# A chain of four graph layers in fp32: projections with the low-feature pass last, and another order of the jobs

### What is the reference?

```python
# layer 0: attention of 8 heads (head dim 32), adjacency as a factor, gate vectors
Q, K, V = x @ Wq + bq, x @ Wk + bk, x @ Wv + bv
s = Q_h @ K_h.T / sqrt(32) + a[:, None] + c[None, :] + b_g + log(adj + 1e-9)   # a, c = x @ w_g halves
x = softmax(s) @ V + x
# layer 1: one head, masked where adj == 0, then layer norm
q, k = x @ Wq + bq, x @ Wk + bk
attn = softmax(where(adj == 0, -1e18, q @ k.T / 16)), zero where masked
x = layernorm(x + (attn @ x) @ Wc) * gamma + beta
# layer 2: additive logits of two vectors
f = x @ fc_w.T + fc_b
m = f @ q_w.T + q_b + (f @ k_w.T + k_b).T + (1 - adj) * -1e9
x = softmax(where(m >= 0, m, 0.01 * m)) @ f + x
# layer 3: attention of 8 heads, adjacency as a factor, output projection, layer norm
s = Q_h @ K_h.T / sqrt(32) + log(clip(adj, 1e-8))
x = layernorm(x + (softmax(s) @ V) @ Wo.T + bo) * gamma + beta
```

### What does the change do?

Each projection's passes are put in the order high x high, high features x low weights, low features x high weights, and the waits for the parts are set ahead of the pass that reads them, not all ahead of the first one. In the last projection (`c_O`) the residual, transposed from `xT`, is added before the low-feature pass and not behind it. The list `ORDER` holds the same jobs in another order, and products stand in other banks. The number and the shapes of the computing instructions stay the same. The projections `b_y` and `b_f` are changed in the manner of `b_t`; they and the middle of the list are cut.

```diff
@@ ORDER @@
-    a_hi.0.0 a_hi.0.1 s_vec.0.3@0 w0_hi.0.0 p_scale.0.0 s_vec.0.1@1 a_lo.0.0 s_vecout.0.1 a_lo.0.1 w0_lo.0.0
-    a_V.0.1@1 w0_hi.0.1 a_V.0.0@2 a_vout.0.1 w0_hi.0.2 w0_lo.0.1 a_hi.1.1 a_lo.1.1 a_hi.1.0 w0_lo.0.2 a_Q.0.0@1
-    a_qout.0.0 a_Q.0.1@3 a_qout.0.1 a_vout.0.0 s_vecout.0.3 a_K.0.0@0 a_lo.1.0 a_K.0.1@1 w_hi.0.0 a_split.0.0
-    a_kout.0.1 a_V.1.0@2 a_kout.0.0 a_rows.0.0@3 a_hi.2.0 a_K.1.1@1 a_rowsout.0.0 a_kout.1.1 a_V.1.1@0 a_Q.1.1@3
-    w_lo.0.0 A_score.0.0 a_hi.2.1 A_score.0.1 a_vout.1.0 A_max.0.1 a_hi.3.0 a_qout.1.1 A_max.0.2 a_vout.1.1
...
-    C_mul.3.0 c_guess.1.0 c_centre.1.0 c_ohi.2.0 c_V.3.0@3 c_olo.2.0 C_mul.3.3 c_olo.2.1 c_zn.1.0 c_vout.3.0
-    C_out.3.1@2 C_out.3.0@3 C_div.3.1 C_div.3.0 c_O.2.0@0 c_ohi.3.1 c_olo.3.1 c_O.3.1@2 c_stats.2.0 c_centre.2.0
-    c_ohi.3.0 c_stats.3.1 c_guess.2.0 c_olo.3.0 c_O.3.0@3 c_zn.2.0 c_stats.3.0 c_guess.3.1 c_guess.3.0
-    c_centre.3.1 c_centre.3.0 c_zn.3.1 c_zn.3.0""".split()
+    p_scale.0.0 a_hi.0.0 a_hi.0.1 s_vec.0.1@1 a_lo.0.1 s_vecout.0.1 s_vec.0.3@1 w0_hi.0.0 w0_hi.0.1 s_vecout.0.3
+    w0_lo.0.0 w0_lo.0.1 a_lo.0.0 a_V.0.0@2 w0_hi.0.2 a_V.0.1@3 a_hi.1.1 w0_lo.0.2 a_Q.0.1@1 a_hi.1.0 a_vout.0.1
+    a_lo.1.0 a_qout.0.1 a_lo.1.1 a_vout.0.0 a_Q.0.0@0 a_K.0.0@3 a_Q.1.0@2 a_qout.0.0 a_split.0.0 a_kout.0.0 a_qout.1.0
+    a_K.0.1@1 a_rows.0.0@3 a_kout.0.1 a_hi.2.0 a_rowsout.0.0 a_V.1.0@0 A_score.0.0 A_score.0.1 A_max.0.2 a_K.1.1@2
+    a_hi.2.1 a_vout.1.0 A_exp.0.2 a_lo.2.1 a_lo.2.0 a_V.1.1@0 A_max.0.3 a_kout.1.1 a_Q.2.1@1 A_turn.0.2@3 a_vout.1.1
...
+    c_vout.3.0 C_mul.3.0 c_stats.1.0 c_guess.1.0 c_ohi.2.0 C_turn.3.3@0 C_mul.3.2 c_olo.2.0 C_turn.3.1@2 C_mul.3.3
+    c_centre.1.0 C_mul.3.1 C_out.3.1@1 c_zn.1.0 c_olo.2.1 C_div.3.1 C_out.3.0@0 c_ohi.3.1 C_div.3.0 c_olo.3.1
+    c_ohi.3.0 c_O.2.0@3 c_olo.3.0 c_O.3.1@2 c_stats.2.0 c_guess.2.0 c_stats.3.1 c_guess.3.1 c_O.3.0@0 c_centre.2.0
+    c_stats.3.0 c_zn.2.0 c_centre.3.1 c_guess.3.0 c_centre.3.0 c_zn.3.1 c_zn.3.0""".split()
@@ -719,23 +716,26 @@
                         gate.wait_ge(*end_of(taker, *before[1:]))
                 return ps_of[kind, q, n]
 
-            PASSES = [(k, i, j) for i, j in ((0, 1), (0, 0), (1, 0)) for k in range(C)]
-
-            def project_T(ps, w, c, src):
-                for k, i, j in PASSES:
-                    last = mm(ps[:, 0:G * P], w[i][:, k, c * P:(c + 1) * P], flat(src[j][:, k]),
-                              start=(k, i, j) == PASSES[0], stop=(k, i, j) == PASSES[-1])
+            HIGH, LOW_WEIGHT, LOW_FEATURE = (0, 0), (1, 0), (0, 1)
+            PASSES = (HIGH, LOW_WEIGHT, LOW_FEATURE)
+
+            def project_T(ps, w, c, src, needs):
+                for i, j in PASSES:
+                    needs(i, j)
+                    for k in range(C):
+                        last = mm(ps[:, 0:G * P], w[i][:, k, c * P:(c + 1) * P], flat(src[j][:, k]),
+                                  start=(i, j) == HIGH and k == 0, stop=(i, j) == LOW_FEATURE and k == C - 1)
                 return last
 
-            def project(ps, src, graphs, w, width, more=False):
+            def project(ps, src, graphs, w, width, needs, residual=None):
                 for n, g in enumerate(graphs):
-                    for k, i, j in PASSES:
-                        last = mm(ps[:, n * width:(n + 1) * width], src[j][:, k, g, :], w[i][:, k, 0:width],
-                                  start=(k, i, j) == PASSES[0], stop=(k, i, j) == PASSES[-1] and not more)
-                    if more:
+                    for i, j in PASSES:
+                        if residual and (i, j) == LOW_FEATURE:
+                            residual(ps[:, n * width:(n + 1) * width], g)
+                        needs(i, j, g)
                         for k in range(C):
-                            last = turn(ps[:, n * width + k * P:n * width + (k + 1) * P], more[:, k, g, :],
-                                        start=False, stop=k == C - 1)
+                            last = mm(ps[:, n * width:(n + 1) * width], src[j][:, k, g, :], w[i][:, k, 0:width],
+                                      start=(i, j) == HIGH and k == 0, stop=(i, j) == LOW_FEATURE and k == C - 1)
                 return last
 
             features = [[hiT[q], loT[q]] for q in range(GROUPS)]
@@ -745,14 +745,16 @@
                 ps = begin(kind, q, n) if bank is not None else None
                 if kind in ("a_V", "a_Q", "a_K"):
                     part = "VQK".index(kind[2])
-                    gate.wait_ge(*end_of("w0_hi", 0, part))
-                    gate.wait_ge(*end_of("w0_lo", 0, part))
-                    gate.wait_ge(*end_of("a_lo", q, 0))
-                    gate.wait_ge(*end_of("a_lo", q, 1))
+
+                    def needs(i, j, g=None):
+                        gate.wait_ge(*end_of("w0_lo" if i else "w0_hi", 0, part))
+                        for c in range(C):
+                            gate.wait_ge(*end_of("a_lo" if j else "a_hi", q, c))
+
                     if kind == "a_V":
-                        last = project(ps, features[q], [n], W0_split["V"], D + 2)
+                        last = project(ps, features[q], [n], W0_split["V"], D + 2, needs)
                     else:
-                        last = project_T(ps, W0_split[kind[2]], n, features[q])
+                        last = project_T(ps, W0_split[kind[2]], n, features[q], needs)
                 elif kind == "a_rows":
                     gate.wait_ge(*end_of("a_split", q))
                     for g in range(G):
@@ -805,16 +807,20 @@
                             last = mm(ps[lanes, C * P:(C + 1) * P], picks[:, c, :], tile_of[r][:, c, n, :],
                                       start=c == 0, stop=c == C - 1)
                 elif kind == "b_t":
-                    for g in range(G):
-                        gate.wait_ge(*end_of("b_lo", q, g))
-                        gate.wait_ge(*end_of("s_qkout", 0, g))
-                    last = project_T(ps, W1qk_split, n, features[q])
+                    def needs(i, j):
+                        for g in range(G):
+                            gate.wait_ge(*end_of("b_lo" if j else "b_hi", q, g))
+                            gate.wait_ge(*end_of("s_qkout", 0, g))
+
+                    last = project_T(ps, W1qk_split, n, features[q], needs)
...
                 elif kind == "b_S":
                     gate.wait_ge(*end_of("b_tout", q, 0))
                     gate.wait_ge(*end_of("b_tout", q, 1))
...
@@ -857,19 +865,26 @@
                         last = mm(by_graph(ps)[:, g], y[q][:, g, n * P:(n + 1) * P], probT[q][:, g, :],
                                   start=True, stop=True)
                 elif kind in ("c_Q", "c_K", "c_V"):
-                    gate.wait_ge(*end_of("c_lo", q, 0))
-                    gate.wait_ge(*end_of("c_lo", q, 1))
-                    gate.wait_ge(*end_of("w_lo", 0, LATE.index(f"W3{kind[2]}")))
+                    def needs(i, j, g=None):
+                        for c in range(C):
+                            gate.wait_ge(*end_of("c_lo" if j else "c_hi", q, c))
+                        gate.wait_ge(*end_of("w_lo" if i else "w_hi", 0, LATE.index(f"W3{kind[2]}")))
+
                     if kind == "c_V":
-                        last = project(ps, features[q], range(G), W3_split["V"], D)
+                        last = project(ps, features[q], range(G), W3_split["V"], D, needs)
                     else:
-                        last = project_T(ps, W3_split[kind[2]], n, features[q])
+                        last = project_T(ps, W3_split[kind[2]], n, features[q], needs)
                 elif kind == "c_O":
-                    for g in graphs_of(q, n):
-                        gate.wait_ge(*end_of("c_olo", q, g))
-                    gate.wait_ge(*end_of("c_bias", q))
-                    gate.wait_ge(*end_of("w_lo", 0, LATE.index("W3O")))
-                    last = project(ps, features[q], graphs_of(q, n), W3_split["O"], D, more=xT[q])
+                    def needs(i, j, g):
+                        gate.wait_ge(*end_of("c_olo" if j else "c_ohi", q, g))
+                        gate.wait_ge(*end_of("w_lo" if i else "w_hi", 0, LATE.index("W3O")))
+
+                    def residual(rows, g):
+                        gate.wait_ge(*end_of("c_bias", q))
+                        for k in range(C):
+                            turn(rows[:, k * P:(k + 1) * P], xT[q][:, k, g, :], start=False, stop=False)
+
+                    last = project(ps, features[q], graphs_of(q, n), W3_split["O"], D, needs, residual)
                 elif kind == "s_qk":
                     gate.wait_ge(w1_loaded, 16)
                     for k in range(C):
```

More of the change, by code:

```diff
@@ L44 @@
[L44 to L93, removed]
@@ new lines @@
+    w0_lo.0.0 w0_lo.0.1 a_lo.0.0 a_V.0.0@2 w0_hi.0.2 a_V.0.1@3 a_hi.1.1 w0_lo.0.2 a_Q.0.1@1 a_hi.1.0 a_vout.0.1
+    a_lo.1.0 a_qout.0.1 a_lo.1.1 a_vout.0.0 a_Q.0.0@0 a_K.0.0@3 a_Q.1.0@2 a_qout.0.0 a_split.0.0 a_kout.0.0 a_qout.1.0
```

(83 more changed lines are left out.)

### What does the profiler show before the change?

The page is one execution under the profiler, slowest core; times in us unless marked ns, Lnnn a source line. Parts: engine busy times, 40 slices in busy tenths (PEclk is TensorE's granted clock), DMA queues, the critical chain, the costliest instruction groups (busy, mean ns, idle before and its releaser), DMA issues.

```text
span 151.3 us, 4247 instructions; the slowest of 8 cores (148.5 to 151.3 us)
## 1 busy us (share of the span) xinstructions
PE 135.7 (90%) x1632; PEld 125.1 (83%) x1632; DVE 111.5 (74%) x299; ACT 102.7 (68%) x340; POOL 60.4 (40%) x100
## 2 busy tenths in 40 slices
...
## 3 DMA queue, kind: packets, MB, share of 16 engines
...
## 4 chain that ended last, share of the span: by engine, by line
PE 33%; DVE 31%; POOL 11%; DMA 8%; issue 5%; SPq 4%; ACT 4%; DVEq 0%; POOLq 0%
PE psum L705 26%; DMA xT<-xT_in 8%; PE psum L708 8%; SPq L286 4%; DVE pT L558 4%; DVE negmax L546 3%; POOL far L365 3%; DVE inverseT L574 3%; DVE row L633 2%; DVE row L641 2%; DVE outT L576 2%; POOL loT L334 2%; DVE stats L608 2%; DVE turned L571 1%; DVE row L629 1%
## 5 line engine op out<-in xcount | busy, mean ns | idle before, releaser
L461 ACT ACTIVATE expS<-psum,negmax 128x128 f32<-128x128 f32 x128 | 35.9, 399 | 6.7 <-DVE negmax L546 6.5
L546 DVE TENSOR_REDUCE negmax<-psum 128x4 f32<-128x512 f32 x32 | 20.6, 681 | 14.8 <-PE psum L705 14.8
L334 POOL TENSOR_TENSOR loT<-xT,hiT 128x256 fp32r<-128x256 f32 x24 | 17.8, 763 | 26.1 <-ACT hiT L413 26.1
L558 DVE SCALAR_TENSOR_TENSOR pT<-adjT,psum 128x512 f32<-128x512 f32 x32 | 21.1, 679 | 4.4 <-PE psum L708 4.3
L708 PE MATMUL psum<-ident,expS 128*128 128x128 f32 x128 | 18.1, 277 | 0.4 <-ACT expS L461 0.4
L387 POOL TENSOR_TENSOR loT<-outT,hiT 128x256 fp32r<-128x256 f32 x8 | 5.8, 736 | 25.2 <-ACT hiT L502 25.2
L708 PEld LDWEIGHTS psum<-ident,expS 128*128 128x128 f32 x128 | 14.0, 141 | 2.0 <-ACT expS L461 0.6
L413 ACT ACTIVATE hiT<-xT 128x256 fp32r<-128x256 f32 x24 | 9.8, 420 | 5.4 <-DMA xT<-xT_in 4.3
L362 POOL TENSOR_TENSOR xT<-xT,outT 128x256 f32<-128x256 f32 x8 | 5.8, 735 | 18.6 <-DVE outT L576 18.6
L705 PE MATMUL psum<-pT,v 128*32 128x128 f32 x256 | 10.1, 276 | 1.0 <-DVE pT L558 1.0
L705 PE MATMUL psum<-pT,picks 128*32 128x128 f32 x256 | 10.0, 273 | 0.0
...
## 6 DMA issues: line engine op xcount, KB each, us to landing
...
```

What stands on the lines that cost most here:

```text
L334: start(eng.tensor_tensor(loT[q][:, n], xT[q][:, n], hiT[q][:, n].bitcast(fp32), ALU.subtract))\
L461: last = start(act(expS[:, t % EXPS, m, :], tiles[:, n, m // G, m % G, :], ACT.Exp, bias=negmax[:, n, m:m + 1]))
L546: start(eng.reduce_max(negmax[:, n, :], tiles[:, n].rearrange("p c g j -> p (c g) j"), axis=AX.X, negate=True)).then_inc(done[kind], 1)
L558: start(eng.scalar_tensor_tensor(out=pT[:, t % OUTS].rearrange("p c g i -> p c (g i)"), in0=merged(adjT[q][:, :, :]), scalar=least, in1=ps ...
```

### How fast was the old version?

| what | before |
|---|---|
| time, median of 3 runs | 152.12 us (151.94 to 152.97) |
| span of the profiled execution, slowest core (core 4) | 151.3 us |
| spans of the 8 cores in it | 148.5 to 151.3 us |
| TensorE (PE) busy | 135.7 us, 90% |
| VectorE (DVE) busy | 111.5 us, 74% |
| ScalarE (ACT) busy | 102.7 us, 68% |
| GpSimd (POOL) busy | 60.4 us, 40% |
| chain that ended last | PE 33%, DVE 31%, POOL 11%, DMA 8%, issue 5% |

### What did the forecast say?

TensorE was taken to bound the kernel, with only its idle time able to go. Gains of 0.5 (start), 0.2 (end) and 1.0 us (new order) sum to 1.7 us, giving 150.4 us, range 148.4 to 152.8 us.

### Did it help?

Change in run time: -1.5%.

The changed kernel takes 150.10 us (median of 4 runs, 149.84 to 150.71) against 152.20 us before (4 runs, 151.94 to 152.97). The ratio is 0.9851, with a 95% interval of 0.9814 to 0.9888: 2.1 us less. In some executions, whatever the kernel, the cores of a die show a lower clock and the time is some per cent longer; the times, ratios and spans in this document leave those out.

What follows compares the result with a forecast made beforehand.

Steps and rivals of the forecast that it cites:

- TensorE's work is a floor, and only its idle time can go: Whole kernel: matmuls stay the same, so TensorE's busy 135.7 us stays; only its 15.6 us of idle time can shrink.
- The start, 0.5 us: At the start, TensorE's 1.2 us wait for the low value weights was to shrink by an estimated 0.5 us.
- The end, 0.2 us: Near the end, an earlier product mostly finds VectorE occupied; 0.2 us allowed of a 0.5 us wait for low features.
- The new list, 1.0 us: Where TensorE still idles, the new order uses looser waits to fill the equivalent of one more gap: 1.0 us, less certain.
- The risk of new gaps, three times 0.98 us: In full stretches, new order and banks hold TensorE back, e.g. for a bank or exponential: three 0.98 us gaps, giving 155.0 us.

### Why was the prediction right?

The forecast was 150.4 us, within 148.4 to 152.8, and the kernel took 150.1 us instead of 152.2. The number was right, but its sum was not: the gain of a typical core was larger than forecast, and a lower clock on some cores, which the forecast did not have, took back a good part of it. That the two came out near the forecast is luck.

**The main cause.** The change makes each projection wait for the low part only ahead of the pass that reads it, and gives the jobs a new order. The time fell because TensorE, which bounds the kernel, no longer stands before a projection until the low part of the features has been subtracted, under a new list of jobs with which that pays. Neither half does it. With the new passes and waits alone the kernel took 0.998 of the time before (152.22 us against 152.92 on the same chip, no sure difference), with the new list alone 0.993 (151.34 us); the whole change took 0.985. With the whole change but each wait put back ahead of the first pass it took 0.994 (151.73 us), as with the list alone, and a typical core (the median of eight) reached its last step of VectorE at 146.52 us, against 143.68 us with the late waits. So under the new list the late waits are worth 0.994 - 0.985 of the time, about 1.3 us, and the new list alone gives the rest.

**TensorE's work is a floor, and only its idle time can go: held for the matmuls, failed for the reading.** Their number and shapes stayed. But the forecast took the busy time as the floor, and on the median core that went from 134.9 to 133.3 us. Short stops of TensorE lie under the record of the matmul before them and count as busy. So the idle time of the old trace was not all that could be won.

**The start, 0.5 us: held as far as can be seen.** The wait for the low value weights went from 1.2 us on the slowest core (1.1 to 3.1 us over all) to at most 0.7 us. By the first reduction of scores the late waits gave 0.48 us under the new list, where runs of the same code differ by 0.47 us.

**The end, 0.2 us: mis-sized.** The forecast was that VectorE would be occupied anyway. Under the old list that is what happened: from the last attention output to the last step a core took 7.21 us before and 7.22 us with the new passes alone. Under the new list the lag between early and late waits grew from 2.18 us when the last attention output was divided (138.79 against 136.61 us) to 2.84 us at the last step: 0.7 us.

**The new list, 1.0 us: held alone, failed in the sum.** Alone it gave 1.1 us by its ratio of 0.9927 (0.0073 x 152.2; 0.5 to 1.8 us by the interval). The failed step is that the terms were added, and that the late waits were priced by the waits of the old kernel's trace, 1.2 and 0.5 us. Those rows say what is left to wait for under the old list, not what late waits are worth under another: from the first reduction of scores to the last step they gave 0.18 us under the old list and 2.36 us under the new one. That the old list keeps projections away from their subtractions and the new one brings them near is the likely reason; it is not measured by itself. In the middle of the kernel, for which the forecast had no term, the late waits gave 1.6 us (the lag grew from 0.48 us at the first to 2.06 us at the last reduction of scores). In all a typical core gained 3.45 us between two profiled runs and 3.1 us by the median span of all runs on one chip, about double the 1.7 us of the sum.

**The risk of new gaps, three times 0.98 us: right in kind, wrong in its way.** The new list did make TensorE wait longer near the end, 1.93 us instead of 0.98 us, not for a bank or an exponential but because VectorE centred rows (0.87 us) ahead of the product that was wanted. The gap itself cost a typical core little. But behind it the granted clock was 0.83 over 130 to 140 us on two of eight cores: the 64 matmuls of the last two attention outputs took 3.55 us there instead of 1.89 us, and those cores ended at 148.3 us where the median was 146.4 us. The time is that of the slowest core, so this took back much of what the forecast had missed. With that gap shortened to 1.15 us, by exchanging two jobs of VectorE and two banks, no core fell to the lower clock there and the kernel took 148.5 us, against 150.2 us for the whole change on the same chip.

Of the Trainium skill, the page "TensorE: Matmul & The Clock Gate", section "What's actually happening", says that "the default state is throttled, and activity releases the throttle." The trace agrees on the cores whose clock fell: behind the idle 1.9 us the 64 matmuls take 3.55 us instead of 1.89 us, and after them, with TensorE at work, the first pair of the output projection takes 0.50 us on both kinds of core. The same gap let it fall on some cores and not on others; why those is not settled by these runs.
